# Context similarity of all tiles computed inside the second attention's pipeline, own tiles in a written-out order

### What does this kernel compute?

```python
x = x + _L1_attn_ref(_layernorm(x), ...)
# cross attention, encoder_hc = layernorm(x), decoder_hq = context of 77 rows
Sim = (hc @ w1)[:, :, None] + (hq @ w2)[:, None, :] + einsum('bid,bjd->bij', hc * w3, hq) + b_sim[0]
A = softmax(Sim, axis=2)
hq_hat = einsum('bij,bjd->bid', A, hq)
Batt = softmax(max(Sim, axis=2), axis=1)
hc_bar = einsum('bi,bid->bd', Batt, hc)[:, None, :]
feats = concatenate([hc, hq_hat, hc * hq_hat, hc * hc_bar], axis=-1)
x = x + feats @ W_qv + b_qv
```

### What was edited?

The layer norm of each finished tile, its transposes, its split in halves, the 13-step similarity product and the maximum move into the attention's pipeline at lags 6 and 7. Their transposes use `psT`, in turn with the three others; x is normalised in place once the own tile has been picked. The common row and the inner bias move too, into a bank that the attention did not use. In the context stage four own tiles are left, and each engine's work up to the projection is written out in an explicit order that begins with the peak of the maxima and the weighted sums.

```diff
+            def new_scale(t, p):
+
+                reached(pool, new_mv_ready, t)
+                freed(pool, new_ready, t)
...
+                for n, (to, a, b, op) in enumerate(steps):
+                    if n:
+                        reached(pool, new_rs_ready, t, n, 4)
+                    nc.gpsimd.tensor_tensor(to, a, b, op).then_inc(new_rs_ready, 1)
...
-            run_stages(pool, [(0, layernorm_scale), (4, once(low_context)), (6, each(low_w2)),
-                              (6, choose)])
+            run_stages(pool, [(6, choose), (6, new_scale), (0, layernorm_scale), (4, once(low_context)),
+                              (6, each(low_w2))])
...
+            def new_statistics(t, p):
+
+                reached(dve, x_added, t)
+                nc.vector.bn_stats(new_stats[:, p, :], x[:, t]).then_inc(new_stats_done, 1)
+                reached(dve, new_stats_done, t)
+                freed(dve, new_rs_ready, t, 3, 4)
+                carry_wait(nc, dve, consts)
+                nc.vector.bn_aggr(new_mv[:, p, :], new_stats[:, p, :]).then_inc(new_mv_ready, 1)
+
+            def low_new(t, p):
+
+                reached(dve, new_high, t)
+                freed(dve, sim_psum, t)
+                flat = "p c t -> p (c t)"
+                nc.vector.tensor_tensor(new_l[:, p].rearrange(flat), psT, new_h[:, p].rearrange(flat),
+                                        ALU.subtract).then_inc(new_low, 1)
+
+            def sim_tops(t, p):
+
+                reached(dve, sim_psum, t)
+                nc.vector.tensor_reduce(late.ntop[:, t:t + 1], psSim, AX_X, ALU.max, negate=True).then_inc(sim_top, 1)
...
-            run_stages(dve, [(4, shift), (3, read_memory(0)), (5, low_a), (3, remember(0)), (2, sigma_q),
+            run_stages(dve, [(4, shift), (3, read_memory(0)), (5, low_a), (6, finish(choose_last)), (6, new_statistics),
+                             (3, remember(0)), (7, sim_tops), (2, sigma_q),
                              (1, low_xn), (0, statistics), (4, combine), (3, read_memory(1)), (2, sigma_k),
-                             (5, residual), (3, remember(1)), (1, once(context_weights)),
-                             (10, each(low_inner)), (6, finish(choose_last))])
+                             (6, low_new), (5, residual), (3, remember(1)), (1, once(context_weights)),
+                             (3, once(common_row)), (5, once(inner_bias)), (10, each(low_inner))])
...
+            def new_normalise(t, p):
+
+                reached(act, new_rs_ready, t, 4, 4)
+                reached(act, chosen, t)
+                nc.scalar.activation(x[:, t], x[:, t], ACT.Identity, scale=new_rs[:, p, 1:2],
+                                     bias=new_rs[:, p, 3:4]).then_inc(new_ready, 1)
+
+            def high_new(t, p):
+
+                reached(act, newT_psum, t)
+                freed(act, sim_psum, t)
+                nc.scalar.copy(new_h[:, p].rearrange(flat), psT).then_inc(new_high, 1)
...
             run_stages(act, [(3, keep_sk), (5, high_a), (4, exponentials), (2, keep_q), (4, keep_pT), (1, high_xn),
-                             (2, keep_k), (2, keep_v), (0, normalise), (3, once(high_context)), (5, each(high_w2)),
+                             (6, new_normalise), (2, keep_k), (6, high_new), (2, keep_v), (0, normalise), (3, once(high_context)), (5, each(high_w2)),
                              (9, each(high_inner))])
...
+                freed(pe, new_low, t)
...
+                freed(pe, new_low, t, back=4)
...
+            def turn_new(t, p):
+
+                reached(pe, new_ready, t)
+                freed(pe, xl_ready, t, back=-5)
+                freed(pe, al_ready, t, back=-1)
+                freed(pe, new_low, t, back=1)
+                for c in range(DC):
+                    mm = nc.tensor.transpose(psT[:, c * P:(c + 1) * P], x[:, t, c * P:(c + 1) * P], ident[:])
+                mm.then_inc(newT_psum, 1)
+
+            def similarity(t, p):
+
+                reached(pe, new_low, t)
+                freed(pe, sim_top, t, back=1)
+                if t == 0:
+                    pe.wait_ge(late.bias_ready, 1)
+                    pe.wait_ge(late.gl_ready, 1)
+                nc.tensor.matmul(psSim, ones[0:1], late.crow[0:1], start=True, stop=False)
+                for n, (s, w) in enumerate([(new_h, late.gh), (new_l, late.gh), (new_h, late.gl)]):
+                    for c in range(DC):
+                        mm = nc.tensor.matmul(psSim, s[:, p, c], w[:, c], start=False, stop=n == 2 and c == DC - 1)
+                mm.then_inc(sim_psum, 1)
+
+            def common_row():
+
+                pe.wait_ge(late.wide_ready, DC)
+                for c in range(DC):
+                    mm = nc.tensor.matmul(psRow, late.wide[:, c], late.ctxT[:, c], start=c == 0, stop=c == DC - 1)
+                mm.then_inc(late.crow_psum, 1)
+
+            def inner_bias():
+
+                pe.wait_ge(late.crow_ready, 1)
+                pe.wait_ge(late.inner_in, 16)
+                for j in range(DC):
+                    for c in range(DC):
+                        mm = nc.tensor.matmul(psBias[:, j:j + 1], late.raw_inner[:, c, j * P:(j + 1) * P],
+                                              late.norm[:, 1, c:c + 1], start=c == 0, stop=c == DC - 1)
+                    mm.then_inc(late.bias_psum, 1)
...
-            run_stages(pe, [(3, turn_sk), (3, read_memory(0)), (5, turn_a), (2, queries), (4, turn_probs), (3, sum_update(0)),
-                            (1, turn_xn), (2, keys), (4, attend), (3, read_memory(1)), (2, values),
-                            (5, out_projection), (3, sum_update(1)), (3, local_scores)])
+            run_stages(pe, [(2, once(common_row)), (4, once(inner_bias)),
+                            (3, turn_sk), (3, read_memory(0)), (5, turn_a), (2, queries), (4, turn_probs), (3, sum_update(0)),
+                            (1, turn_xn), (2, keys), (7, similarity), (4, attend), (3, read_memory(1)), (2, values),
+                            (6, turn_new), (5, out_projection), (3, sum_update(1)), (3, local_scores)])
...
-            run_stages(pool, [(0, layernorm_scale), (0, spread(11, FIRST, low_first)),
-                              (5, finish(peak)), (6, finish(sum_weights)), (4, spaced(whole_xn)),
-                              (7, finish(add_biases))], N)
+            peak()
+            layernorm_scale(0, 0)
+            layernorm_scale(1, 1)
+            sum_weights()
+            layernorm_scale(2, 0)
+            layernorm_scale(3, 1)
+            run_stages(pool, [(0, whole_xn), (0, add_bias)], OWN)
+            for g in range(FIRST):
+                low_first(g)
...
-            run_stages(dve, [(5, tops), (0, statistics), (0, aggregate), (3, low_xn), (5, finish(peak)),
-                             (6, finish(minus_peak)), (7, finish(inverse_sum)), (6, spaced(divide)),
-                             (7, spaced(product)), (8, spaced(low_z)), (1, begin(common_row)), (11, begin(inner_bias)),
-                             (9, finish(mean_weights))], N)
+            peak()
+            statistics(0, 0)
+            aggregate(0, 0)
+            minus_peak()
+            statistics(1, 1)
+            aggregate(1, 1)
+            inverse_sum()
+            for k in (2, 3):
+                statistics(k, k % 2)
+                aggregate(k, k % 2)
+            low_xn(0, 0)
+            low_xn(1, 1)
+            tops(0, 0)
+            divide(0, 0)
+            low_xn(2, 0)
+            tops(1, 1)
+            divide(1, 1)
+            keep_means()
...
+            scaled_weights(0)
+            scaled_weights(1)
+            product(2, 0)
+            low_scaled_weights(0)
+            low_z(2, 0)
+            product(3, 1)
+            low_scaled_weights(1)
+            low_z(3, 1)
+            scaled_weights(2)
+            scaled_weights(3)
+            low_scaled_weights(2)
+            low_scaled_weights(3)
             run_stages(dve, [(0, residual), (1, inner_normalise), (2, low_xs), (3, low_a)], OWN)
...
-            run_stages(act, [(3, high_xn), (1, normalise), (0, spread(11, FIRST, high_weights)), (5, for_own(exponentials)),
-                             (6, finish(mean_exponentials)), (6, begin(keep_context)), (6, spaced(keep_pT)), (7, finish(keep_sums)),
-                             (7, spaced(high_z)), (9, finish(mean_weights))], N)
+            normalise(0, 0)
+            mean_exponentials()
+            normalise(1, 1)
+            high_xn(0, 0)
+            normalise(2, 0)
...
+            high_scaled_weights(2)
+            high_scaled_weights(3)
+            for g in range(FIRST):
+                high_weights(g)
             run_stages(act, [(2, high_xs), (3, high_a)], OWN)
...
-                pe.wait_ge(z_ready, OWN)
...
-            run_stages(pe, [(2, turn_xn), (4, similarity), (7, finish(weighted_sums)), (8, finish(mean)),
-                            (0, begin(common_row)), (2, spread(0, DC, context_w1)), (6, spread(0, DC, inner_bias)),
```

(152 more changed lines are left out.)

25 lines of the change are left out of this document (15 added, 10 removed).

### What did one profiled run look like?

One profiled execution on the slowest core, in us unless ns is written; L12 is line 12 of the kernel. 1 busy time (PEld: TensorE's weight loads), 2 busy tenths in 40 slices (PEclk: granted clock), 3 DMA queues, 4 the chain that ended last, 5 costly groups with the idle time before them and its releaser, 6 DMA issues. The chain is left out here.

```text
span 1131.0 us, 24967 instructions; the slowest of 8 cores (1124.1 to 1131.0 us)
## 1 busy us (share of the span) xinstructions
PE 986.8 (87%) x9652; PEld 663.5 (59%) x9722; DVE 767.3 (68%) x1553; ACT 648.2 (57%) x1422; POOL 363.0 (32%) x637
## 2 busy tenths in 40 slices
PE   3999976899989848988869999999999688799996
PEld 1454434566656514444447778777777455467885
DVE  4435425589999646889737888898888645476653
ACT  3234227777666638988947666666564144227763
POOL 2433422113334126788721031212122235332000
PEclk9999997899999989989989999999999869889999
DMA  8400800000000050000020000100000051003551
GB/s 261 154 2 30 268 0 2 1 2 1 1 2 2 2 196 1 1 1 1 1 81 2 2 2 3 39 3 2 3 2 2 23 190 38 1 2 130 187 164 43
DMA packets 13454, 52.24 MB, mean 46 GB/s; under 512 B 2635, under 2 KB 2891, under 8 KB 10008
## 3 DMA queue, kind: packets, MB, share of 16 engines
q1 hardware_dynamic: 12904, 47.49, 12.6%
q10 hardware_dynamic: 432, 3.15, 0.9%
HBM read 49.58 MB, written 1.05 MB: 45 GB/s over the span
## 5 line engine op out<-in xcount | busy, mean ns | idle before, releaser
L643 ACT ACTIVATE x_probs<-x_banks,x_ntop 128x77 f32<-128x77 f32 x256 | 79.1, 334 | 22.2 <-DVE x_ntop L525 22.2
L1300 POOL TENSOR_TENSOR a_rs<-a_mv,all_eps 128x1 f32<-128x1 f32 x16 | 3.0, 190 | 197.7 <-DVE a_mv L1349 197.7
L1115 PE MATMUL f_banks<-store_store,f_qhT 128*128 128x512 bf16 x248 | 59.0, 388 | 2.7 <-DVE all_x L1026 1.5
L1105 PE MATMUL f_banks<-store_first,f_qxT 128*128 128x512 bf16 x125 | 40.8, 409 | 22.6 <-ACT f_qxT L1041 22.5
L2084 DVE TENSOR_TENSOR store_store<-store_store 128x1024 bf16<-128x1024 f32 x30 | 37.2, 1241 | 28.0 <-ACT store_store L2134 27.9
L643 ACT ACTIVATION_READ_ACCUMULATOR x_probs<-x_banks,x_ntop 128x1 f32 x256 | 55.1, 215 | 0.0
L990 DVE SCALAR_TENSOR_TENSOR f_hid<-f_banks,store_scale,f_b 128x512 f32<-128x512 f32 x64 | 45.4, 745 | 13.3 <-DMA f_b<-in_b_f 8.3
L1637 PE MATMUL a_banks<-a_xh,store_wh 128*128 128x128 bf16 x512 | 50.5, 222 | 3.2 <-ACT a_v L1529 1.8
L2389 PE MATMUL l_banks<-all_x,store_store 128*128 128x256 bf16 x384 | 48.4, 277 | 4.2 <-DVE all_x L2112 3.2
L1637 PE MATMUL a_banks<-a_xl,store_wh 128*128 128x128 bf16 x512 | 50.4, 222 | 0.0
L1637 PE MATMUL a_banks<-a_xh,store_wl 128*128 128x128 bf16 x512 | 50.3, 222 | 0.0
(11 more groups left out here) (380 smaller groups left out, 2979.2 us busy)
## 6 DMA issues: line engine op xcount, KB each, us to landing
store_store<-in_w_f SPq DMA_DIRECT2D x32, 512.0 KB, 4.2
store_store<-in_w_f SPq DMA_DIRECT2D x8, 1024.0 KB, 17.0
all_x<-in_x SPq DMA_DIRECT2D x16, 256.0 KB, 3.4
store_store<-in_w_x SPq DMA_DIRECT2D x4, 1024.0 KB, 7.9
store_store<-in_w_a ACTq DMA_DIRECT2D x3, 1024.0 KB, 12.3
store_store<-in_w_x0q SPq DMA_DIRECT2D x1, 1024.0 KB, 7.9
store_store<-in_w_x0k SPq DMA_DIRECT2D x1, 1024.0 KB, 10.4
store_store<-in_w_x0v SPq DMA_DIRECT2D x1, 1024.0 KB, 13.0
```

The lines of the kernel that those rows point to most:

```text
L643: e = nc.scalar.activation(probs[:, p, h], psS(j)[:, n], ACT.Exp, bias=ntop[:, p, h:h + 1], accum_out=total[:, p, h:h + 1])
L1105: mm = nc.tensor.matmul(psH(n), qxT[:, p, c, :], ffn.up(c)[:, n * D:(n + 1) * D], start=c == 0, stop=c == DC - 1)
L1115: mm = nc.tensor.matmul(psY, qhT[:, p, c, :], ffn.down(c), start=c == 0, stop=c == FC - 1)
```

### What were the times without the change?

| | before |
|---|---|
| median of three executions | 1132.49 us |
| profiled execution, its own time | 1132.79 us |
| its span, slowest core | 1131.0 us |
| TensorE busy over the span | 986.8 us, 87% |
| VectorE busy | 767.3 us, 68% |
| ScalarE busy | 648.2 us, 57% |
| GpSimd busy | 363.0 us, 32% |
| granted clock, 780 to 800 us (second attention) | 1.00 |
| granted clock, 900 to 920 us (context stage) | 0.78 |
| granted clock, 960 to 991 us (context stage) | 0.87 |

### Did it help?

Slower: a run takes 2.5% more time than it did.

The changed kernel takes 1160.73 us (median of four executions, 1160.05 to 1162.29) against 1132.49 us before. The ratio is 1.0249, with a 95% interval from 1.0231 to 1.0267: slower by about 28 us, where 1133 us and at most 1153 us had been forecast.

The account below looks back on a forecast made before the run. TensorE was taken to set the pace of the second attention, busy 19.3 of 20 us. The attention 39 us longer and the context stage 38 us shorter summed to near zero: 1133 us, between 1112 and 1153.

Parts of the forecast that it names:

- The second attention was put 39 us longer: Second attention: the moved work makes it about 39 us longer, including 5 us for common row and inner bias.
- the moved transposes and similarity: Second attention, TensorE: one tile's transposes and similarity take 1.36 us, or 22 us for sixteen tiles.
- 2 to 2.5 us a period: Second attention: each full period gets 2 to 2.5 us longer, some 20 us over nine periods.
- VectorE was to come near 20 us of work: Second attention: VectorE gets 1.9 us more a tile, so its load and TensorE's both near 20 us a period.
- VectorE idles before the new maximum: Second attention: the maximum, ahead of sigma_q, waits for TensorE's product made after the keys; the next softmax starts late.
- The common row and inner bias: Second attention, TensorE: these two moved parts add about 5 us.
- draining and extra iterations: End of the second attention: 8 us over the draining periods, and about 6 us for two more iterations, a pure chain.
- The growing stall at the shared transpose bank: Transpose bank: a growing stall would give 1155 us; the chance of slower by over 2% was 0.11.
- The context stage was put 38 us shorter: Context stage, 91.3 us up to the projection: 38 us saved, 27 of work and 11 of waits and clock.
- waits and clock: Context stage: waits and stretches at a low granted clock shrink, saving 11 us.
- the mean chain now runs first, beneath the own tiles: Context stage: the mean chain runs first, beneath the own tiles; given as the reason that waits shrink.
- the stretches at a low granted clock would shrink: Context stage: stretches at a low granted clock, 0.62 in one window, shrink; part of the 11 us for waits and clock.

### Why was the prediction wrong?

The change moved sixteen tiles' similarity out of the context stage into the second attention, and wrote the own tiles' work out in an order that starts with the peak over all rows. The prediction put the first part at 39 us longer, the second at 38 us shorter, and 1133 us in sum. Measured were 1160.7 us.

- **The second attention was put 39 us longer and got 45.3 us longer** (context stage starting at 945.85 instead of 900.54 us), so this step was nearly right in its sum, by errors that partly cancel. TensorE had no room there, and a full period grew from 18.49 to 20.24 us, with TensorE 1.64 us busier; the moved transposes and similarity had been read at 1.36 us a tile. The forecast of 2 to 2.5 us a period was a little high: the nine full periods grew by 1.74 to 1.88 us, 16.3 us in sum where 20 had been put. Its reason was wrong in part. VectorE was to come near 20 us of work, and was busy for 17.1 of 20.24 us. That VectorE idles before the new maximum was right: 2.3 us each period. With that maximum taken later the periods shrank to 19.97 us and the attention by 3 us, though the kernel's time stayed within its noise. The common row and inner bias were put at 5 us; the period that has the bias alone grew by 6.8 us. The largest miss here is the pipeline's end, forecast at 14 us of draining and extra iterations. The last periods before the last score maximum grew by 4.2 us, and the way from there to the next stage by 17.8 us, from 17.2 to 35.0 us: 22 us. There the last output projection stands behind transposes that wait 4.6 us for the previous tile's layer norm. The growing stall at the shared transpose bank, which the forecast gave as the way to a slower kernel, did not come: over the attention's full periods TensorE waits at most 0.5 us at a time, for VectorE's values from the memory.
- **The context stage was put 38 us shorter and got 13.6 us shorter. This is the step that failed**: of the 38 us, 27 were work and 11 were waits and clock, for the reason that "the mean chain now runs first, beneath the own tiles". TensorE's busy time fell by 27 us, from 72.0 to 45.2, but its idle time rose by 13.3 us, from 19.3 to 32.6. That the 27 us came out is partly luck, as the work left would have taken 33.1 us at a clock of 0.96. The chain runs first, and holds the own tiles up. The new order alternates on GpSimd between reductions over the partitions and the own tiles' layer norm scales, and GpSimd stood still at each of the four crossings: 10.0, 11.2, 5.8 and 7.3 us. The own tiles' first transposes start 24 us into the stage and TensorE waits 18.9 and then 6.0 us. After the projection the kernel was 2.2 us shorter than before, so the profiled core's balance is 45.3 less 13.6 less 2.2, or 29.5 us longer.
- **This is the main cause of the measured outcome.** With an ordinary copy in place of each of the two reductions, and all else as changed, the kernel took 1126.0 us, 34.7 us less, and 7.1 us less than the kernel before (ratio 0.9934, 0.9918 to 0.9951). The stage took 38.8 us, not 77.7: 27 us less of TensorE's idle time, and 12 us less of busy time for the same products at a higher clock. With all the work in place but both reductions next to each other behind the layer norm scales it took 1144.0 us.
- **The clock.** The forecast held that the stretches at a low granted clock would shrink. They grew: 0.70 over the stage against 0.80 before. In the window from 956.0 to 967.4 us TensorE had no busy time at all and a granted clock of 0.50, the lower of its two levels (1.2 of 2.4 GHz). The same products took 45.2 busy us, against 33.1 us at 0.96 in the kernel without reductions. The low level reached into dense work as well: from 985.95 to 1000 us, behind the second wait, TensorE was busy for 12.4 of 14.1 us, at 0.50. How much idle time costs how much clock is not shown: with the reductions next to each other TensorE was idle for 15.3 us of the stage instead of 32.6, and its clock was 0.70 all the same.
- **Why the page before did not warn.** The same two reductions stood there, and without them the kernel before was only 3.5 us faster. The stop into the first one lay in 8.7 us without work, none lay between the two, and the way back showed as 6.9 us of "issue" before bias additions that nobody waited for yet. That entry was the sign: an engine that waits for nothing the profile shows, just behind a reduction.

The Trainium skill's "GPSIMD Engine Reference", section "Instruction dispatch", states that the first call to a freshly loaded kernel of GpSimd's costs some 6 us with no visible instruction in the profile. The trace agrees in size for the way into a reduction while the queues are quiet: 5.7 to 6.3 us over the eight cores in the third crossing, and 5.7 to 6.7 us in the first with the weight loads held back. Third crossings of 9.2 to 10.3 us, on four cores of two other kernels, were longer than that. That these stops are such a load of code is an inference; the runs show the stop, its places and its lengths. The way back costs as much or more, 6.9 to 7.5 us in the fourth crossing.

With the crossings taken away the stage was 52.5 us shorter than before the change (38.8 against 91.3 us), so the forecast of 38 us was also too low for a stage without them. Two errors of opposite sign were in that term, and the larger one set the outcome.

### What carries over to other kernels?

Before GpSimd's work is put in a new order, list its operations by kind and count how often it goes from ordinary operations to a reduction over the partitions and back: each crossing in the changed stage stopped it for 5.7 to 15.5 us over the eight cores, and which engine waits behind it decides the price. Keep such operations next to each other, in a stretch in which nothing else needs the engine. When work moves into a stage whose engine is busy for 19.3 of 20 us, it arrives at full price, and the emptied stage must give back more than that, with waits and clock counted.

### What did the runs show of the hardware?

- The stops are longer while the core's DMA engines are busy: 8 to 15.5 us in 13 of the 16 first and second crossings on the eight cores with the weight loads running, 5.7 to 7.7 us in the same crossings with the large loads held back. Four crossings of 9.2 to 10.3 us with the core's own queues quiet, in two kernels, are left open.
- The entry into a reduction cost nothing where GpSimd had had nothing to do: behind 8.7 us without work the first reduction of the kernel before started 0.14 us after its input was written. How long a gap it takes was not tried.
- The time of the slowest core need not follow a gain that a stage shows: 3.1 us were won in the slowest core's attention by one move on VectorE, and the kernel took 1159.8 us where it had taken 1160.7. The cores reach the attention's first score maximum up to 6 us apart, at 606.0 to 611.6 us in the changed kernel, and this spread is larger than the gain.
